# GpSimd's elementwise work in whole operations instead of halves

## The edit

The masked keys (512 columns read for each of two heads), the bias (4 tiles of 128), the low part of h (4 tiles) and the low part of the gated values (480 or 320 columns) were each two instructions of half the width, with one signal after the second. They become one instruction each. The low part of the weights goes from four quarters to two halves, since each half waits for its own high part. The arithmetic and all waits and signals stay.

```diff
             def mask_k(m):
...
-                for h in range(2):
-                    ins = g.tensor_tensor(kx[u][:, 4 * h:4 * h + 4, :, :],
...
-                ins.then_inc(s_kx, 1)
+                g.tensor_tensor(kx[u][:, :, :, :],
+                                k_plain[:, :].rearrange("p (b k) -> p b k", b=8)
+                                .unsqueeze(2).to_broadcast([P, 8, 2, SEQ]),
+                                cv["mj"].unsqueeze(1).unsqueeze(3).to_broadcast([P, 8, 2, SEQ]), ALU.mult
+                                ).then_inc(s_kx, 1)
             def residual(m):
...
-                for h in range(2):
-                    tiles = slice(4 * m + 2 * h, 4 * m + 2 * h + 2)
...
+                tiles = slice(4 * m, 4 * m + 4)
+                g.tensor_tensor(x1_all[:, tiles, :], x1_all[:, tiles, :],
+                                bo_sb.unsqueeze(1).to_broadcast([P, 4, D]), ALU.add).then_inc(s_xb, 1)
             def h_low(m):
...
-                for h in range(2):
-                    two = slice(2 * h, 2 * h + 2)
-                    ins = g.tensor_tensor(lo[:, two, :], h_ring[:, m % 2, two, :], hi[:, two, :].bitcast(F32),
-                                          ALU.subtract)
-                ins.then_inc(s_hlo, 1)
+                g.tensor_tensor(lo, h_ring[:, m % 2, :, :], hi.bitcast(F32), ALU.subtract).then_inc(s_hlo, 1)
             def weights_low(n):
-                for k in range(4):
-                    if k % 2 == 0:
-                        pool.wait_ge(s_whi, 2 * n + k // 2 + 1)
-                    cols = slice(k * WCOLS // 4, (k + 1) * WCOLS // 4)
+                for k in range(2):
+                    pool.wait_ge(s_whi, 2 * n + k + 1)
+                    cols = slice(k * WCOLS // 2, (k + 1) * WCOLS // 2)
                     ins = g.tensor_tensor(w_parts[:, n % 3, 1, cols], w_raw[:, cols],
                                           w_parts[:, n % 3, 0, cols].bitcast(F32), ALU.subtract)
                 ins.then_inc(s_wlo, 1)
             def low_part(i, c):
...
-                for cols in (slice(0, n // 2), slice(n // 2, n)):
-                    ins = g.tensor_tensor(gated_lo[i % 2][:, c, cols], gated[:, q % RING, cols],
-                                          gated_hi[i % 2][:, c, cols].bitcast(F32), ALU.subtract)
-                ins.then_inc(s_glo, 1)
+                g.tensor_tensor(gated_lo[i % 2][:, c, 0:n], gated[:, q % RING, 0:n],
+                                gated_hi[i % 2][:, c, 0:n].bitcast(F32), ALU.subtract).then_inc(s_glo, 1)
```

More of the change, by code:

```diff
@@ L508, in mask_k @@
                 used(pool, s_ts, 4 * (m - 1))
-                for h in range(2):
-                    ins = g.tensor_tensor(kx[u][:, 4 * h:4 * h + 4, :, :],
-                                          k_plain[:, h * MT // 2:(h + 1) * MT // 2].rearrange("p (b k) -> p b k", b=4)
-                                          .unsqueeze(2).to_broadcast([P, 4, 2, SEQ]),
-                                          cv["mj"].unsqueeze(1).unsqueeze(3).to_broadcast([P, 4, 2, SEQ]), ALU.mult)
-                ins.then_inc(s_kx, 1)
+                g.tensor_tensor(kx[u][:, :, :, :],
[3 more added lines that the diff above has]
+                                ).then_inc(s_kx, 1)
             def residual(m):
@@ L520, in residual @@
                 pool.wait_ge(s_xn, 4 * (m + 1))
-                for h in range(2):
-                    tiles = slice(4 * m + 2 * h, 4 * m + 2 * h + 2)
-                    ins = g.tensor_tensor(x1_all[:, tiles, :], x1_all[:, tiles, :],
-                                          bo_sb.unsqueeze(1).to_broadcast([P, 2, D]), ALU.add)
-                ins.then_inc(s_xb, 1)
+                tiles = slice(4 * m, 4 * m + 4)
+                g.tensor_tensor(x1_all[:, tiles, :], x1_all[:, tiles, :],
+                                bo_sb.unsqueeze(1).to_broadcast([P, 4, D]), ALU.add).then_inc(s_xb, 1)
             def ln2(m):
```

## The program it belongs to

```python
x = x + xattn(layernorm(x), ctx, ctx, Wq, bq, Wk, bk, Wv, bv, Wo, bo)
hidden = layernorm(x)
probs = softmax(hidden @ gate_w.T)                # 8 experts, top 2 kept, capacity 20
...
dispatch = einsum('bsm,bsec->ebcm', hidden, dispatch_mask)
h1 = einsum('ebcm,emh->ebch', dispatch, w1)       # 128 -> 448
h3 = einsum('ebcm,emh->ebch', dispatch, w3)
expert_out = einsum('ebch,ehm->ebcm', silu(h1) * h3, w2)
x = x + einsum('ebcm,bsec->bsm', expert_out, combine_mask)
```

## Where the time went without the edit

| what | value |
|---|---|
| median of 3 runs | 422.21 us (420.99 to 426.71) |
| profiled execution | 417.61 us, its span 415.8 us |
| busy in the span | TensorE 385.2, VectorE 255.9, ScalarE 228.5, GpSimd 222.2 us |
| chain that ended last | TensorE 47%, VectorE 2%, GpSimd 1% of the span |
| mean granted TensorE clock | 0.937 of full speed |
| 60 to 100 us (attention) | TensorE 38.56 busy of 40, GpSimd 31.38, clock 1.00 |
| 140 to 185 us (end of attention) | TensorE 35.56 of 45, GpSimd 12.61, clock 0.56 |
| 250 to 300 us (experts) | TensorE 50.00 of 50, VectorE 33.56, GpSimd 27.54, clock 1.00 |

### One profiled run, no edit

How to read it: one execution, slowest core, us unless ns; L and a number is a source line. 1 busy time by engine, 2 the same in 40 slices (tenths; PEclk the granted TensorE clock), 3 DMA queues, 4 the chain that set the end, 5 groups by cost and what they waited for, 6 DMA issues and landing times.

```text
span 415.8 us, 10905 instructions
## 1 busy us (share of the span) xinstructions
PE 385.2 (93%) x4212; PEld 317.1 (76%) x4212; DVE 255.9 (62%) x586; ACT 228.5 (55%) x449; POOL 222.2 (53%) x353
## 2 busy tenths in 40 slices
PE   6899999999989899768889999999999999999996
PEld 2487778878877788657567678777988877899885
DVE  6566658577896643442685885756756665564543
ACT  3466557666657532225557765666666555574521
POOL 3566495967859190031674554456675655553410
PEclk9999999999999955555999999999999999999999
DMA  7651615335160602000025433000033333004702
GB/s 228 192 170 69 236 24 216 91 148 201 38 209 5 210 37 105 2 2 0 0 77 191 150 141 140 0 0 3 1 140 140 139 140 139 2 0 150 231 25 78
DMA packets 14402, 42.33 MB, mean 102 GB/s; under 512 B 912, under 2 KB 9616, under 8 KB 11792
## 3 DMA queue, kind: packets, MB, share of 16 engines
q1 hardware_dynamic: 14352, 41.64, 29.6%
HBM read 28.01 MB, written 13.63 MB: 100 GB/s over the span
## 4 chain that ended last, share of the span: by engine, by line
PE 47%; DVE 2%; POOL 1%; issue 1%; DVEq 0%
PE ps L1329 8%; PE ps L1330 7%; PE ps L1331 7%; PE ps L1470 4%; PE ps L1409 4%; PE ps L1447 3%; PE ps L1412 3%; PE ps L1410 3%; PE ps L1317 2%; PE ps L1426 2%; PE ps L1417 1%; PE ps L1416 1%; POOL h_ring L541 0%; DVE gated L1016 0%; DVE x_all L1036 0%
## 5 line engine op out<-in xcount | busy, mean ns | idle before, releaser
L588 POOL TENSOR_TENSOR gated_lo<-gated,gated_hi 128x240 fp32r<-128x240 f32 (+1 forms) x144 | 95.0, 684 | 93.7 <-ACT gated_hi L712 93.2
L1016 DVE TENSOR_TENSOR gated<-ps,silu 128x480 f32<-128x480 f32 (+1 forms) x96 | 57.8, 602 | 49.8 <-PE ps L1331 21.3
L721 ACT ACTIVATE silu<-ps 128x480 f32<-128x480 f32 (+1 forms) x72 | 37.9, 526 | 57.9 <-PE ps L1331 56.6
L1329 PE MATMUL ps<-slots,w_parts 128*128 128x480 f32 (+1 forms) x168 | 66.0, 393 | 1.8 <-DVE gated L1016 1.1
L650 ACT ACTIVATE probs_t<-ps 128x1024 f32<-128x1024 f32 x32 | 32.8, 1024 | 59.8 <-PE ps L1212 59.7
L1330 PE MATMUL ps<-slots,w_parts 128*128 128x480 f32 (+1 forms) x168 | 61.7, 367 | 0.0
L1331 PE MATMUL ps<-slots,w_parts 128*128 128x480 f32 (+1 forms) x168 | 61.5, 366 | 0.0
L857 DVE TENSOR_REDUCE row_max<-ps 128x16 f32<-128x1024 f32 x32 | 39.1, 1223 | 33.0 <-PE ps L1203 32.9
L1208 PE MATMUL ps<-qx,kx 32*128 32x128 f32 x512 | 54.6, 328 | 0.8 <-issue 0.8
L712 ACT CAST gated_hi<-gated 128x480 fp32r<-128x480 f32 (+1 forms) x96 | 52.4, 546 | 4.8 <-DVE gated L1016 3.1
L1203 PE MATMUL ps<-kx,qx 32*128 32x128 f32 x512 | 47.1, 311 | 2.7 <-DVE maxima_t L866 1.2
(11 more groups left out here) (121 smaller groups left out, 800.7 us busy)
## 6 DMA issues: line engine op xcount, KB each, us to landing
w_parts<-w_kept SPq DMA_DIRECT2D x12, 1408.0 KB, 6.1
w_kept<-w_parts SPq DMA_DIRECT2D x8, 1408.0 KB, 9.3
w_raw<-in_weights SPq DMA_DIRECT2D x8, 704.0 KB, 5.4
x_all<-in_x SPq DMA_DIRECT2D x8, 256.0 KB, 5.6
ctx_ring<-in_ctx_t SPq DMA_DIRECT2D x8, 256.0 KB, 6.5
out<-x_all SPq DMA_DIRECT2D x8, 256.0 KB, 4.2
aug_raw<-in_aug SPq DMA_DIRECT2D x1, 256.0 KB, 4.6
late_sb<-in_late SPq DMA_DIRECT2D x1, 146.0 KB, 4.2
```

The costliest lines, as they stand in the source:

```text
L588: ins = g.tensor_tensor(gated_lo[i % 2][:, c, cols], gated[:, q % RING, cols], gated_hi[i % 2][:, c, cols].bitcast(F32), ALU.subtract)
L721: s.activation(silu[:, c % 2, 0:n], ps[:, c % 2, 0:n], ACT.Silu).then_inc(s_si, 1)
L1016: v.tensor_tensor(gated[rows, q % RING, 0:n], ps[rows, bank, 0:n], silu[rows, c % 2, 0:n], ALU.mult).then_inc(s_gt, 1)
L1329: mm(to, w_parts[:, slot, 1, cols], hi, start=True, stop=False)
```

## Measured

Run time went up by 1.1%.

Over 20 runs of each kernel the median was 421.3 us before (413.76 to 429.15) and 421.35 us after (419.69 to 429.25). The ratio of after to before is 1.011, with a 95% interval of 1.0067 to 1.0153: slower by about 1%. It compares, of each kernel, the runs within 1.5% of its own fastest, nine before (mean 416.99 us) and 17 after (421.57 us), since the time that TensorE spends at its lower clock moves a single run by more than the change does. So the 1.1% depends on that choice: over all 20 runs the means are 420.85 and 422.57 us, 0.4% apart, and the medians agree.

The account below looks back on a forecast made before the run. TensorE was taken to bound the kernel where the change acts, GpSimd following. From 422.2 us, both VectorE waits give back 0.4 us; with some shift by chance, 421.5 us, 8 chances in 10 between 414.5 and 427.5 us.

Parts of the forecast that it names:

- GpSimd's work shrinks and turns into waits for ScalarE: Whole kernel: 112 GpSimd instructions go, some 21 us of work, which turns into longer waits for ScalarE's high parts.
- One removed instruction: GpSimd's low parts: the overhead per instruction that doesn't scale with columns, estimated at about 0.19 us.
- the wait behind the second normalisation: Expert stage: VectorE waited 2.90 us for a low part, TensorE lost 1.06 us; one removed overhead gives back 0.2 us.
- VectorE's other wait: The second of only two VectorE waits for a low part, 3.8 us in all; both together give back 0.4 us.
- nearly all of the saved work lies off the path: GpSimd's some 21 us: no signal came after a first half, so nobody starts later.
- The sum: Whole kernel: 422.2 less 0.4 us for both VectorE waits, with some shift by chance, 421.5 us.
- the long stretch at half clock: TensorE's half clock from 145 to 196 us starts while GpSimd is idle, and should stay.
- The strongest way to the other side: 24 tiles: whole GpSimd instructions hold VectorE some 0.5 us longer, once or twice each; slower by over 2% had chance 0.12.
- Its row for a one-hot without GpSimd close by: VectorE's one-hot took 0.48 us without a GpSimd operation close by, 0.91 us beside one.
- The price, 431 us: Time if half of VectorE's extra holding, some 0.5 us once or twice in each of 24 tiles, reaches TensorE.
- The number 421.5 us: Predicted time of the whole kernel, with 8 chances in 10 between 414.5 and 427.5 us; within 2% 0.76.

## Looking back

### Why the prediction was right or wrong

The main cause that the runs isolate: a whole GpSimd instruction holds VectorE's instructions with two on-chip inputs for longer, and in expert tile 1 that reaches TensorE. VectorE's one-hots there (the matrices by which TensorE gathers a tile's tokens) went from 0.91 and 0.48 us to 1.46 and 0.92 us, TensorE's wait for the copy behind them from 1.36 to 2.18 us, and about 1 us after that wait TensorE's clock fell to half for some 3.4 us. With nothing but these few instructions made whole, the kernel took 2.7 us longer in its profile, 0.9 us by the wait and 1.5 us by the clock, and came out at 1.0051 (1.0017 to 1.0084) of the kernel before; with only these put back into halves, the changed kernel came to 1.0023 (0.9971 to 1.0076) instead of 1.011. Among runs with like time at half clock, putting them back takes out 1.2 us of the 3 us between the two kernels. So this is between two fifths and four fifths of the loss, by the measure taken, and the rest is open.

The Trainium skill (SBUF — State Buffer, Who interferes with whom) says that a VectorE instruction with two SBUF inputs contends with a GpSimd instruction that reads SBUF, and that whichever issues first holds the other off for its whole instruction. The trace agrees for the one-hots of tile 1: each of the longer ones started inside a GpSimd instruction and ended 0.35 us after it, and before the change the one of 0.48 us had started 0.06 us ahead of its GpSimd neighbour. In one run VectorE was held through four GpSimd instructions, 3.67 us.

Point by point:

- That GpSimd's work shrinks and turns into waits for ScalarE was right: 18.0 us less, estimated at 21, and those waits went from 93.2 to 106.6 us. One removed instruction was sized at 0.19 us and gave, for the gated values, 0.13 to 0.20 us of busy time.
- That the wait behind the second normalisation gives back 0.2 us was right in kind: VectorE's wait for the low part went from 2.90 to 2.77 us and TensorE's loss behind it from 1.06 to 0.93 us. VectorE's other wait, 0.92 us at 304 us, is gone, where TensorE was busy all the time.
- The step that failed is that nearly all of the saved work lies off the path, because no signal came after a first half and so nobody starts later. It followed signals alone. No signal came later, but VectorE did: the two one-hots that it does next, within 5 us of that wait, lost 1 us to GpSimd, and TensorE lost 0.8 us more in the wait behind them and, measured with only these instructions whole, 1.5 us to the clock. The sum had this at nothing.
- That the long stretch at half clock, from 145 to 196 us before, should stay came true in the main (about 48 us of it in the changed kernel's profile, 51 us before). What was left out is that the clock can fall anew. Eight kernels have a profile, the two of the diff and six variants. In four of them the clock fell late in TensorE's wait for the slots copy, before its second gather beside tile 1, or about 1 us after it: the wait was 2.2 us in the changed kernel, with its weights in quarters and with tiles 0 and 1 alone whole, and 3.6 us with the attention loop alone whole. In the other four the clock stayed at full there: the wait was 1.3 or 1.4 us, or TensorE got two matmuls of zeros to do meanwhile.
- The strongest way to the other side named the right mechanism: VectorE waits for a running GpSimd instruction to end, a whole one costs it 0.5 us more. (Its row for a one-hot without GpSimd close by, 0.48 us, was misread: a GpSimd instruction started 0.06 us behind it.) The price, 431 us, assumed that half of it reaches TensorE in all 24 tiles. Where TensorE is full it reaches nothing: in the 145 us from 250 us on before, and from 257.3 us on after, the same work, VectorE was 3.4 us busier (88.25 to 91.62) and TensorE as busy as before (144.81 and 144.69). It was seen to cost only where VectorE is close to being waited for, in tile 1 and, by 0.5 us, in tile 4.
- The number 421.5 us is next to the measured median of 421.35 us, but not by its own argument: the median before, in the same 20 runs, was 421.3 us. The forecast was 0.4 us faster. Like for like the kernel is slower: by 1.1% by the ratio, by about 3 us or 0.7% between runs with like time at half clock. That the number fits is luck, of runs that spread over 15 us.

What stays open: the intervals of 1.0023 and 1.011 overlap a little, and with tiles 0 and 1 put back into halves, the runs with 45 to 53.5 us of half clock are still 1.6 to 2.1 us above those of before. About 0.5 us of it is seen, in tile 4, where a routing step of VectorE takes 1.08 us beside a whole low part and 0.56 us beside halves. The rest wasn't isolated; the weights are not it, since alone they gave 416.8 us beside 416.6 us in these runs. In the profiles, 1.5 us of the 2.2 us by which that kernel is longer than the one before is there before tile 1's one-hots (VectorE's product after its wait starts at 209.12 us, not at 207.66 us), at like time at half clock but with the half clock in other places: 3.4 us of it come near 34 us, and all five profiled kernels that take the weights' low part in halves have such an early fall, the three with quarters none. Whether that is the whole instructions of the attention loop or where the clock happened to fall isn't shown. Nor is it settled what the attention loop's other whole instructions cost: that kernel gave 1.0115 in 6 runs, with VectorE held for 3.67 us in its profile, and the same program up to 218 us gave 1.0023.

### What to carry to other kernels

Fewer, longer GpSimd instructions save their overhead on GpSimd, and lengthen the longest time for which VectorE can be held; look which VectorE instructions have two on-chip inputs, and whether TensorE waits behind one of them. Where it does, keep GpSimd's pieces short there and make them whole elsewhere; the best mix wasn't searched for here, and short pieces held VectorE for 3.67 us once. A wait of TensorE is priced by its own length and by what the clock does after it, and kernels whose clock wanders are compared at like lengths of half clock, which leaves out what a further fall costs.

### What the runs showed of the hardware that was not expected

- A wait of about 2.2 us, 0.8 us longer than before, was followed by some 3.4 us at 1.2 GHz instead of 2.4 GHz, in which TensorE started 10 matmuls instead of 21; the fall cost more than the wait. With two matmuls of zeros in the wait the clock stayed at full (one profile).
- One VectorE instruction of 64x480 that takes about 0.65 us when nothing is in its way lasted 3.67 us, through four GpSimd halves that followed each other. It didn't get its turn between them.
- The same program took from 410.20 to 434.07 us in 29 runs, with 31 to 86 us at half clock by the mean clock of each run.
